# The last maxima's pass between the two halves of the last convolution group, and the odd sums behind the maxima

## The edit

On TensorE the last component of the last convolution group is issued in two halves, with the second pass of unit 1's maxima (`max_scores(n + 1, 1, 1)`) between them. On VectorE the first low exponentials and the second maxima of unit 1 come ahead of the odd sums of the last group, and the last low value block behind the second low exponentials. On ScalarE the last high value block (`v_hi(b, 3)`) moves from between the two exponentials of unit 0 to behind the row copy of unit 1. TensorE waits for three value blocks ahead of the first values, and for the fourth ahead of the second half of the keys.

```diff
--- before.py
+++ after.py
@@ -806,7 +806,7 @@
                 split3(conv_bank(g), wqh[:, c * P:(c + 1) * P], wql[:, c * P:(c + 1) * P], m[0], m[1],
                        True, True).then_inc(s_cv, 1)
 
-            def conv(b, cg, i):
+            def conv(b, cg, i, halves=range(2)):
 
 
                 comp, kind, cols = WINO[i], cg // 2, slice(cg % 2 * P, (cg % 2 + 1) * P)
@@ -832,13 +832,14 @@
                     mm(o, wh[:, 1, :], mh, False, True).then_inc(s_cv, 1)
                 else:
 
-                    for half in range(2):
+                    for half in halves:
                         oh_ = o[:, half * INNER:(half + 1) * INNER]
                         for dy in range(3):
                             at = (2 * (cg - 2) + half) * P + dy * HALFW
                             last = split3(oh_, uh[:, comp, at:at + P], ul[:, comp, at:at + P],
                                           wch[:, 1, dy, comp, :], wcl[:, 1, dy, comp, :], dy == 0, dy == 2)
-                    last.then_inc(s_cv, 1)
+                    if 1 in halves:
+                        last.then_inc(s_cv, 1)
 
 
             def out_transpose(n, hf):
@@ -998,12 +999,12 @@
 
                 more = last and b + 1 < B
                 if split is not None:
-                    wait(pe, s_vhi, split)
+                    wait(pe, s_vhi, split - 1)
                 for k in range(2 * QC):
                     n = n0 + k
                     head = stk_next[(k + 2) // QC] if (k + 2) % QC == 0 else None
                     for p in range(2):
-                        values(n, k, p, range(0, 2), split if k == 0 and p == 0 else None)
+                        values(n, k, p, range(0, 2), split - 1 if split is not None and k == 0 and p == 0 else None)
                         if more and p == 1:
                             if 1 <= k <= 5:
                                 prepare(b + 1, k + 1)
@@ -1027,7 +1028,9 @@
                             if route is not None and k == 1 and p == 1:
                                 wait(pe, s_pr, route + 2)
                             max_scores(n + 2, k + 2, p, head)
-                        values(n, k, p, range(4, KC))
+                        if split is not None and k == 0 and p == 0:
+                            wait(pe, s_vhi, split)
+                        values(n, k, p, range(4, KC), split if k == 0 and p == 0 else None)
 
             def batch(b):
                 prev = None if first(b) else b - 1
@@ -1066,8 +1069,9 @@
                 conv(b, 3, 2)
                 max_scores(n + 1, 1, 0)
                 scores(n, 0, 0, b)
-                conv(b, 3, 3)
+                conv(b, 3, 3, [0])
                 max_scores(n + 1, 1, 1)
+                conv(b, 3, 3, [1])
                 scores(n, 0, 1, b)
                 if prev is not None:
                     pe.wait_ge(s_lg, b + 0)
@@ -1303,11 +1307,13 @@
                     wait(act, t_h, 4 * j - 4)
                 copy(xnh[j % 2][:, :], TX).then_inc(t_xnh, 1)
 
-            def pair(n0, last=False, b=None, route=None, split=None):
+            def pair(n0, last=False, b=None, route=None, split=None, values_of=None):
                 more = last and b + 1 < B
                 for k in range(2 * QC):
                     if not (last and k == 7):
                         row_copy(n0 + k + 1, k + 1)
+                        if values_of is not None and k == 0:
+                            v_hi(values_of, 3)
                         if more and k == 3:
                             square(b + 1)
                         exps(n0 + k + 1, k + 1, 0)
@@ -1360,11 +1366,10 @@
                 v_hi(b, 2)
                 act.wait_ge(s_rlo, b * 8 + 7)
                 exps(b * UNITS, 0, 0)
-                v_hi(b, 3)
                 act.wait_ge(s_rlo, b * 8 + 8)
                 exps(b * UNITS, 0, 1)
                 for hp in range(HEADS // 2 - 1):
-                    pair(b * UNITS + hp * 8, route=prev if hp == 1 else None,
+                    pair(b * UNITS + hp * 8, route=prev if hp == 1 else None, values_of=b if hp == 0 else None,
                          split=b - WPREP if hp == 2 and 0 <= b - WPREP < EXP // 2 else None)
                 pair(b * UNITS + UNITS - 8, True, b)
 
@@ -1921,11 +1926,11 @@
                 even_odd(b, 3, 0)
                 take_max(n + 1, 1, 0)
                 v_lo(b, 2)
+                exp_lo(n, 0, 0)
+                take_max(n + 1, 1, 1)
                 even_odd(b, 3, 1)
-                exp_lo(n, 0, 0)
+                exp_lo(n, 0, 1)
                 v_lo(b, 3)
-                take_max(n + 1, 1, 1)
-                exp_lo(n, 0, 1)
                 if prev is not None:
                     emptied(prev)
                 for hp in range(HEADS // 2 - 1):
```

## The program it belongs to

```python
# B, C, H, W = 8, 128, 32, 32; HEADS, DH = 8, 32
inp = x + 2.0 * sinu
q = conv2d(inp, wq)
k = conv2d(inp, wk, 1, 1)
v = conv2d(inp, wv, 1, 1)
q, k, v = (split_heads(q), split_heads(k), split_heads(v))
q = q * cos + rotate_every_two(q) * sin
k = k * cos + rotate_every_two(k) * sin
dots = jnp.einsum('bhid,bhjd->bhij', q, k) * SCALE
attn = jax.nn.softmax(dots, axis=-1)
attn = jnp.einsum('bhij,hg->bgij', attn, mix)
out = jnp.einsum('bhij,bhjd->bhid', attn, v)
```

## The kernel as it stood

| | before |
|---|---|
| median of 3 runs | 2792.2 us (2788.88 to 2793.63) |
| the profiled execution's own time | 2792.06 us |
| its span | 2790.3 us |
| PE (TensorE matmul) busy | 2712.3 us, 97% |
| DVE (VectorE) busy | 2280.6 us, 82% |
| ACT (ScalarE) busy | 1636.4 us, 59% |
| POOL (GpSimd) busy | 1255.7 us, 45% |
| granted TensorE clock, mean | 0.994 |

### Profiler output for the unedited kernel

One profiled execution on the slowest core, in us unless ns is written; L12 is line 12 of the kernel. 1 busy time (PEld: TensorE's weight loads), 2 busy tenths in 40 slices (PEclk: granted clock), 3 DMA queues, 4 the chain that ended last, 5 costly groups with the idle time before them and its releaser, 6 DMA issues.

```text
span 2790.3 us, 50908 instructions
## 1 busy us (share of the span) xinstructions
PE 2712.3 (97%) x19690; PEld 2555.4 (92%) x19690; DVE 2280.6 (82%) x3759; ACT 1636.4 (59%) x2650; POOL 1255.7 (45%) x946
## 2 busy tenths in 40 slices
PE   6999999999999999999999999999999999999996
PEld 5999989998999999998999899998999899988886
DVE  6778888888988888878888888888888898868664
ACT  3566546663666456663666466654666466667771
POOL 4144433555146514643245514651354424636773
PEclk9999999999999999999999999999999999999998
DMA  2645121102202021112111121203010200237885
GB/s 100 225 177 210 47 99 35 31 28 81 57 25 76 24 87 39 36 53 99 39 40 60 59 64 39 76 13 98 24 33 26 99 24 28 73 96 234 269 272 217
DMA packets 96343, 238.05 MB, mean 85 GB/s; under 512 B 19704, under 2 KB 24386, under 8 KB 96102
## 3 DMA queue, kind: packets, MB, share of 16 engines
q1 hardware_dynamic: 87014, 217.84, 23.7%
q0 software_dynamic: 9088, 16.94, 1.7%
HBM read 131.23 MB, written 105.30 MB: 85 GB/s over the span
## 4 chain that ended last, share of the span: by engine, by line
PE 82%; DVE 8%; POOL 4%; issue 3%; ACT 2%; DMA 1%; SPq 0%; POOLq 0%; DVEq 0%; ACTq 0%
PE PV L743 53%; PE ST L743 15%; PE MX L743 12%; POOL acc L640 1%; DVE E L1553 1%; DVE mcol L1588 1%; DVE E L1554 1%; DVE rt L1558 1%; PE PV L1126 1%; POOL rt L633 1%; DVE ul L1512 1%; PE MX L994 1%; DVE vt L1536 1%; DVE vt L1544 0%; PE PV L851 0%
## 5 line engine op out<-in xcount | busy, mean ns | idle before, releaser
L640 POOL TENSOR_TENSOR acc<-acc,tmp 128x256 f32<-128x256 f32 x448 | 707.3, 1579 | 1249.8 <-DVE tmp L1611 1247.8
L1200 ACT ACTIVATE Eh<-ST 128x1024 fp32r<-128x1024 f32 x512 | 525.4, 1026 | 640.1 <-PE ST L743 639.5
L743 PE MATMUL PV<-vh,Eh 128*128 128x258 f32 x4096 | 753.9, 286 | 0.0
L743 PE MATMUL PV<-vh,El 128*128 128x258 f32 x4096 | 745.6, 284 | 0.0
L743 PE MATMUL PV<-vl,Eh 128*128 128x256 f32 x4096 | 738.0, 282 | 4.4 <-DVE vl L1583 4.4
L1588 DVE TENSOR_REDUCE mcol<-MX 128x1 f32<-128x1024 f32 x512 | 624.8, 1220 | 117.5 <-PE MX L743 108.3
L743 PEld LDWEIGHTS PV<-vh,Eh 128*128 128x128 f32 x4096 | 615.8, 189 | 29.0 <-issue 6.7
L1597 DVE TENSOR_TENSOR El<-E,Eh 128x1024 fp32r<-128x1024 f32 x512 | 638.6, 1247 | 0.0
L743 PEld LDWEIGHTS PV<-vl,Eh 128*128 128x128 f32 x4096 | 600.6, 189 | 6.1 <-DVE vl L1583 6.1
L743 PEld LDWEIGHTS PV<-vh,El 128*128 128x128 f32 x4096 | 597.1, 189 | 0.3
L1200 ACT ACTIVATE E<-ST 128x1024 f32<-128x1024 f32 x512 | 522.0, 1020 | 0.0
(11 more groups left out here) (268 smaller groups left out, 3273.4 us busy)
## 6 DMA issues: line engine op xcount, KB each, us to landing
rows<-xr SPq DMA_DIRECT2D x68, 520.0 KB, 6.3
stk<-rt SPq DMA_DIRECT2D x64, 512.0 KB, 2.8
kst<-stk SPq DMA_DIRECT2D x192, 128.0 KB, 2.7
qst<-stk SPq DMA_DIRECT2D x192, 128.0 KB, 3.0
wt<-wall SPq DMA_DIRECT2D x39, 514.0 KB, 4.3
wt<-wall SPq DMA_DIRECT2D x39, 512.5 KB, 4.8
xrow<-rows SPq DMA_DIRECT2D x39, 260.0 KB, 4.3
xr<-in_x_dram SPq DMA_DIRECT2D x8, 512.0 KB, 3.7
```

The lines of the kernel that those rows point to most:

```text
L640: nc.gpsimd.tensor_tensor(acc[:, ic, :], acc[:, ic, :], tmp[:, p, :], ALU.add).then_inc(s_acc, 1)
L743: return nc.tensor.matmul(o, w, m, start=start, stop=stop)
L1200: return nc.scalar.activation(o, i, func, **kw)
```

## Measured

Change in run time: +1.0%.

| | before | after |
|---|---|---|
| median | 2792.3 us (2788.88 to 2793.63, 4 runs) | 2819.34 us (2816.34 to 2820.56, 4 runs) |
| ratio to before | | 1.010, 95% interval 1.0086 to 1.0113 |
| the profiled execution's own time, and its span | 2792.06, 2790.3 us | 2818.88, 2817.1 us |
| PE busy | 2712.3 us | 2725.2 us |
| granted TensorE clock, mean | 0.994 | 0.986 |

The kernel is 27.0 us slower, 1.0%. TensorE has the same 19690 products, yet is busy 12.9 us longer, and idle 13.9 us longer: (2817.1 - 2725.2) - (2790.3 - 2712.3).

What follows compares the result with a forecast made beforehand. The prediction took TensorE to set the end, with scores about 2.6 us later per batch and smaller terms cancelling: 8 batches times 2.6 is 20.8 us, so 2792.2 + 20.8 = 2813 us, between 2804.0 and 2821.0 us.

Steps and rivals of the forecast that it cites:

- the chain: VectorE, last conversion stage: from 395.07 us low exponentials (1.22), maxima (1.22), odd sums (0.69) to 398.2; scores about 2.6 us later.
- the small transpose: VectorE, behind the maxima: a cost set, with a short value-block wait, against the time coming back; no size of its own.
- what comes back behind the scores: TensorE, after the late scores: at most 0.55 us a batch regained from the low value block's wait, taken as offset.
- a wait for the moved value block: Last value block, now behind the row copy: a short wait, with the transpose taken as equal to the 0.55 us.
- The prediction's rival: TensorE's conversion-stage waits all go if VectorE reaches odd sums by convolution's end: 12.4 us, 2779.8 us; faster by over 0.2%: 0.04.

## Looking back

### Why the time went up, and where the prediction was off

**The main cause, shown.** VectorE takes the last odd sums behind the first low exponentials and the second maxima of unit 1, and TensorE cannot write the second half of unit 0's scores before the odd sums have been read out of that bank. TensorE's wait for them rose from 0.40 to 2.98 us in seven of the eight batches, and from 0.31 to 2.81 us in the first. With VectorE's order alone changed in the kernel before, the time was 2818.28 us, 25.9 us slower; with the odd sums alone put back ahead in the changed kernel it was 2799.53 us instead of 2819.34. Both directions name the order. They do not add up with the rest of the change: 25.9 us alone and 6.7 us for the rest by itself make more than the measured 27.0 us, so the two overlap in part.

**The part of the order that costs.** It is the low exponentials more than the maxima. They need ScalarE's full-precision exponentials, which ended at 395.38 us in the second batch, and VectorE idled 0.80 us for them; their own time, 1.2 us, comes on top. With the low exponentials put behind the odd sums, and the maxima still ahead, the kernel took 2802.6 us instead of 2819.34.

**How the forecast of the wait fared.** The prediction had the chain right: low exponentials from the end of ScalarE's exponentials, then the maxima, then the odd sums, and the scores 2.6 us later than before. They came 2.90 us later: the odd sums ended 3.32 us behind the exponentials and not 3.13, since the small transpose behind the maxima (0.25 us) stands ahead of them as well, and the scores began another 0.14 us behind the sums.

**The step that failed.** The prediction set what comes back behind the scores (at most 0.55 us, the old wait for the low value block) equal to the small transpose and a wait for the moved value block, and so took 2.6 us a batch, 20.8 us in all; it had no term for TensorE's clock. The sum was short by both. The size of each was read from the starts of the same high exponentials on ScalarE in two traces, batch by batch. With throwaway products in TensorE's waits for the odd sums and for the next unit's row of maxima the clock stayed at 1.00, and a batch cost 2.9 us, 23.5 us in all: 2.7 us more than the prediction's. In the changed kernel the clock fell to 0.50, the level of 1.2 GHz, in the wait or soon behind it in all eight batches, and in none before; that adds 6.5 us in the trace, and 5.6 us by the medians (2819.34 us, and 2813.78 with the throwaway products).

These two come to 9.2 us in the trace, and the predicted 2813 us was only 6.3 us short, by chance. The trace has one more stretch of low clock (1.5 us, at 1776 us). But its first exponentials started 4.0 us earlier than in the trace before, a time that differed by -4.0 to +1.1 us among the changed kernel and its six variants, whose code ahead of that place does the same; so the 30.0 us of the eight stages (23.5 + 6.5) became 27.5 at the last exponentials, and 26.8 between the spans. The range of 2804 to 2821 us held 2819.34 with 1.7 us to spare, and its sum has no term for the clock.

The page "TensorE: Matmul & The Clock Gate" of the Trainium skill, section "HAM oscillation — how this bites in real kernels", tells of a kernel that waits for data ahead of each tile of work and so starts every tile at the low clock. The trace agrees in four of the eight batches, whose delayed scores began at the low clock; in the four others the clock fell 0.6 to 1.6 us behind the end of a wait of 2.8 to 3.0 us.

**Why the clock is not half of the loss,** though TensorE's busy time rose by 12.9 us of 26.8. A slow TensorE counts as busy also in time in which it would have waited. Between the delayed scores and those of the next unit (unit 1) it mainly fills the time until ScalarE has written the row of maxima, behind the second exponentials. In the third batch the clock was back at 1.00 by about 711 us, as unit 1's scores began at 710.90, and the batch cost 2.92 us, no more than at full clock; in the second it stayed low until about 407 us, 4.5 us past the start of unit 1's scores, and the batch cost 4.52 us.

**The other side, which did not come.** The prediction's rival was that TensorE's three waits of before, for the odd sums (3.1 us), the low value block (4.4) and the row of maxima (4.9), 12.4 us in all, would go if VectorE reached the odd sums in time. It reached them late, and the wait for them rose to 23.6 us. The wait for the low value block is gone, and that for the row of maxima fell to 0.9 us, but neither is a gain: the work behind the late scores was late already. Part of the second fall comes of the slow TensorE ahead of it; with throwaway products in the wait for the odd sums, and a low clock in only three batches, it was 9.9 us.

**The rest of the change** costs too. With the odd sums put back ahead the kernel was still 6.7 us over before. With the last value block put back between ScalarE's exponentials as well it was 2795.34 us, 2.95 us over before (the ratio's interval is 1.0002 to 1.0022): so the block costs about 3.8 us. Its high and low part stand behind the row copy in the changed kernel, and TensorE needs them right after; that this is how it costs is argued. The remaining 2.95 us belong to what was left: the maxima's pass between the halves of the convolution, the maxima ahead of the last low value block, and the finer waits for value blocks. The trace of that run points to the pass: counted from the first half of unit 0's scores, the convolution ended at 3.63 us instead of 2.85, and the second half of the scores began at 4.49 us instead of 3.71, both 0.78 us later, of which 0.44 were left at unit 1's scores. The pass alone was not tried.

### What to carry to other kernels

Before work of one engine is put ahead of a step that another engine waits for, look at what that work itself waits for: here 1.2 us of low exponentials brought with them a wait of 0.80 us for ScalarE, and with the low clock behind it cost 16.7 us over eight batches. A new wait on TensorE can have a second price, the low clock behind it (6.5 us here), so read the granted clock by stretches, not from the mean. And do not split a loss by busy and idle time: a slowed engine that fills a wait costs nothing there; compare the starts of the same instructions instead.

### What was not expected of the hardware

- In the changed kernel the clock fell in eight of eight stages with one wait of 2.8 to 3.0 us. In the kernel with throwaway products in TensorE's wait for the odd sums alone, where waits of 0.45 and 1.24 us stood 2.6 us apart, it fell in three of eight; with 1.27 and 1.14 us, where the low exponentials alone stood behind the odd sums, in two of eight; with 0.87 and 0.96 us, where the odd sums were put back ahead, in none of eight. Each fall cost 0 to 1.6 us, by how long it lasted past the row copy. In the changed kernel the low clock behind the eight waits lasted 47.8 us in all, and cost 6.5.
- The clock can fall without any idle time in the record: at 1776 us of the changed kernel's trace it fell to 0.50 while TensorE was busy throughout, 1.6 us behind sixteen products of one column each, which took 1.84 us. The stretch in us, its length, TensorE's busy time and products, the granted clock, the DMA's share and GB/s:

```profile
1774.00:1776.00 2.00, 2.00 (x16) 0.98 0.04 8
1776.00:1778.00 2.00, 2.00 (x11) 0.50 0.10 33
```

  The same sixteen products stand in three other batches of that trace, with no fall behind them. In the trace with VectorE's order alone changed the clock fell likewise behind one of the four, at 1159 us, again 1.6 us behind them, and again it cost 1.5 us. What made the difference stays open.
